# A four-layer tower on one core: dense experts in one stage, roots on GpSimd in another, four buffers in the expert loops

### What is the reference?

```
# layer 1, after a layer norm: 16 experts, 4 chosen, one shared expert
s = sigmoid(x @ gate_w.T);  chosen = top4(s + gate_b)
w = s[chosen] / sum(s[chosen]) * 2.5
y = sum over chosen e of  w_e * ((silu(x @ G_e) * (x @ U_e)) @ D_e)
h += y + (silu(x @ G_s) * (x @ U_s)) @ D_s          # G, U: 256 x 128, D: 128 x 256

# layer 3, after a layer norm: weights rounded to -1, 0, 1 by their mean magnitude
g = gelu(x @ Q(W_fc).T)                             # 1024 wide
h += layernorm(g, ln_w, ln_b) @ Q(W_proj).T         # (g - mean) / sqrt(var + eps)
```

### What was edited?

Layer 1's expert stage becomes `stage_moe_dense`: every expert works on every token, chunk by chunk, and a token's weight is zero for experts that it did not choose. The norm and the choice for chunk k + 1 are done in six parts between the experts of chunk k. In `stage_moe`, still used for layers 0 and 2, the row and result buffers go from two to four, the sync queue only loads, and ScalarE's queue stores. In the ternary stage both roots go from ScalarE (square root, then a reciprocal on VectorE) to GpSimd, as an addition of eps and a power of -0.5.

```diff
@@ class Norm
+            def root(self, e, k, power, r=0):
+                e.wait_ge(self.var_ready, k + 1)
+                e.tensor_tensor(self.rstd[r][:, :], self.mv[r][:, :, 1], eps[0:TP, 0:self.n], ALU.add).then_inc(self.rstd_made, 1)
+                e.wait_ge(self.rstd_made, k + 1)
+                e.tensor_tensor(self.sd[r][:, :], self.rstd[r][:, :], power[:, 0:self.n], ALU.pow).then_inc(self.sd_ready, 1)
...
@@ stage_moe
-            xs = [st.sb(f"xs{r}", [P, 2, D]) for r in range(2)]
+            xs = [st.sb(f"xs{r}", [P, 2, D]) for r in range(4)]
-            ys = [st.sb(f"ys{r}", [P, 2, D]) for r in range(2)]
+            ys = [st.sb(f"ys{r}", [P, 2, D]) for r in range(4)]
...
@@ scalar
+                    with e.Fori(0, NPR // 4 - 1) as i:
+                        for m in range(4):
+                            turn(4 * i + m + 2, m % 2)
+                            middle(4 * i + m + 2, m % 2)
+                            turned(4 * i + m + 1, 1 - m % 2)
+                            store(4 * i + m, m)
...
@@ sync
-                    with e.Fori(0, NPR // 2 - 1) as i:
-                        for r in range(2):
-                            e.wait_ge(tr_ready, KB * NCH + 2 * i + r + 1)
-                            load(2 * i + r + 2, r)
-                            store(2 * i + r, r)
+                    for m in range(4):
+                        load(m, m)
+                    with e.Fori(0, NPR // 4 - 1) as i:
+                        for m in range(4):
+                            e.wait_ge(tr_ready, KB * NCH + 4 * i + m + 1)
+                            load(4 * i + m + 4, m)
...
+        def stage_moe_dense(n_ffn, loads, NE, shared, NHB, kind):
...
+            def pieces(prep, k, r, nxt, x):
+                if nxt and x - POS + 1 in range(6):      # POS = 2
+                    prep(k + 1, 1 - r, x - POS + 1)
...
+                @block.tensor
+                    def gate_up(k, r, x):
+                        for b in range(NHB):
+                            n = x * NHB + b
+                            slot = (r * NG_ + n) % 2
+                            e.wait_ge(h_made, k * NG_ + n + 1)
+                            for g in range(1 if relu else 2):
+                                w0 = n * P if relu else (2 * x + g) * P
+                                for kb in range(KB):
+                                    m = e.matmul(gu[slot][g][:, 0:CW], FW1[:, kb, w0:w0 + P], xT[r][:, kb, :],
+                                                 start=kb == 0, stop=kb == KB - 1)
+                            m.then_inc(gu_ready, 1)
...
+                        for j in range(CT):              # down(k, r, x)
+                            y = py[j][:, 0:D]
+                            e.wait_ge(y_used, (k * NY + x) * CT + j + 1)
+                            for b in range(NHB):
+                                m = e.matmul(y, hb[(r * NX + x) % 2][b][:, TP * j:TP * j + TP], FW2[:, x * NHB + b, :],
+                                             start=b == 0, stop=b == NHB - 1)
+                            m.then_inc(y_ready, 1)
...
+                    def body(k, r, nxt):
+                        e.wait_ge(x_ready, KB * k + 2)
+                        for x in range(NX):
+                            pieces(prep, k, r, nxt, x)
+                            gate_up(k, r, x)
+                            if x:
+                                down(k, r, x - 1)
+                        for x in range(NX - 1, NY):
+                            down(k, r, x)
...
+                @block.vector
+                    def accumulate(k, r, x):
+                        for j in range(CT):
+                            if x == 0:
+                                m = e.tensor_scalar(ya[r][:, j, :], y, C[r][:, j, 0:1], None, ALU.mult)
+                            else:
+                                m = e.scalar_tensor_tensor(out=ya[r][:, j, :], in0=y, scalar=C[r][:, j, x:x + 1],
+                                                           in1=ya[r][:, j, :], op0=ALU.mult, op1=ALU.add)
+                            m.then_inc(y_used, 1)
+                    def body(k, r, nxt):
+                        for x in range(NX):
+                            pieces(prep, k, r, nxt, x)
+                            e.wait_ge(sg_ready, n + 1)
+                            e.tensor_tensor(hb[(r * NX + x) % 2][0][:, :], sg[slot][:, :], gu[slot][1][:, 0:CW],
+                                            ALU.mult).then_inc(h_made, 1)
+                            if x:
+                                accumulate(k, r, x - 1)
+                        for x in range(NX - 1, NY):
+                            accumulate(k, r, x)
...
@@ stage_ternary
-                        e.reciprocal(frs[:, :], fsd[:, :]).then_inc(own, 1)
-                        e.wait_ge(own, OWN * t + 2)
...
-                    def root(t):
-                        e.wait_ge(v_ready, t + 1)
-                        e.activation(fsd[:, :], fmv[:, 1:2], ACT.Sqrt, bias=eps[0:TP, :]).then_inc(s_ready, 1)
...
+                @block.gpsimd
+                    def root(t):
+                        e.wait_ge(v_ready, t + 1)
+                        e.tensor_tensor(fve[:, :], fmv[:, 1:2], eps[0:TP, :], ALU.add).then_inc(e_ready, 1)
+                        e.wait_ge(e_ready, t + 1)
+                        e.tensor_tensor(frs[:, :], fve[:, :], power[:, :], ALU.pow).then_inc(s_ready, 1)
...
-        stage_moe(1, NL1, 16, 1, 1, "sigmoid")
+        stage_moe_dense(1, NL1, 16, 1, 1, "sigmoid")
```

More of the change, by code:

```diff
@@ L224, in vector_apply, with vector_scaled @@
                                         self.rstd[r][:, j:j + 1], ALU.subtract, ALU.mult)
+                i.then_inc(self.xn_ready, 1)
+            def root(self, e, k, power, r=0):
[3 more added lines that the diff above has]
+                e.tensor_tensor(self.sd[r][:, :], self.rstd[r][:, :], power[:, 0:self.n], ALU.pow).then_inc(self.sd_ready, 1)
+            def vector_scaled(self, e, k, r=0):
+                self.vector_stats(e, k)
+                e.wait_ge(self.sd_ready, k + 1)
+                e.wait_ge(self.tr_ready, self.signals * k + 1)
+                for j in range(self.n):
+                    i = e.tensor_scalar(self.xn[r][:, j, :], H[:, self.n * k + j, :], self.mv[r][:, j, 0:1],
+                                        self.sd[r][:, j:j + 1], ALU.subtract, ALU.mult)
                 i.then_inc(self.xn_ready, 1)
@@ L1553, in stage_moe @@
             sy_used = st.sem("sy_used")
-            xs_loaded = [st.sem(f"xs_loaded{r}") for r in range(2)]
-            ys_stored = [st.sem(f"ys_stored{r}") for r in range(2)]
+            xs_loaded = [st.sem(f"xs_loaded{r}") for r in range(4)]
+            ys_stored = [st.sem(f"ys_stored{r}") for r in range(4)]
             gu_ready = st.sem("gu_ready")
@@ L1732, in turned, with leave @@
                         e.tensor_copy(hT[r][:, :, :, :].rearrange("p g b t -> p (g b t)"), bk[HTB[r]][:, 0:2 * SLOTS]).then_inc(ht_used, 1)
-                    def leave(n, r, i):
+                    def leave(n, m, i):
                         e.wait_ge(y_ready, 2 + n + 1)
-                        e.wait_ge(ys_stored[r], 16 * i + 1)
-                        e.tensor_copy(ys[r][:, :, :].rearrange("p a b -> p (a b)"), bk[YB[r]][:, :]).then_inc(y_used, 1)
+                        e.wait_ge(ys_stored[m], 16 * i + 1)
+                        e.tensor_copy(ys[m][:, :, :].rearrange("p a b -> p (a b)"), bk[YB[m % 2]][:, :]).then_inc(y_used, 1)
                     hidden(0, 0)
@@ L1741, in _ @@
                     turned(0, 0)
-                    with e.Fori(0, NPR // 2 - 1) as i:
[L1743 to L1751, removed]
+                    with e.Fori(0, NPR // 4 - 1) as i:
+                        for m in range(4):
+                            leave(4 * i + m, m, i)
+                            hidden(4 * i + m + 2, m % 2)
+                            turned(4 * i + m + 1, 1 - m % 2)
+                    last = NPR // 4 - 1
+                    for m in range(4):
+                        leave(4 * last + m, m, last)
+                        if m < 2:
+                            hidden(4 * last + m + 2, m % 2)
+                        if m < 3:
+                            turned(4 * last + m + 1, 1 - m % 2)
                     added = 0
@@ L1827, in _, with store @@
                     turned(0, 0)
[L1828 to L1835, removed]
+                    def store(n, m):
+                        e.wait_ge(y_used, 2 + n + 1)
+                        e.dma_start(YSD[bass.ds(n * 2 * SLOTS, 2 * SLOTS), :].rearrange("(g p) d -> p g d", p=SLOTS), ys[m][:, :, :])\
+                            .then_inc(ys_stored[m], 16)
+                    with e.Fori(0, NPR // 4 - 1) as i:
+                        for m in range(4):
+                            turn(4 * i + m + 2, m % 2)
+                            middle(4 * i + m + 2, m % 2)
+                            turned(4 * i + m + 1, 1 - m % 2)
```

(97 more changed lines are left out.)

222 lines of the change are left out of this document (added).

### What did one profiled run look like?

How to read it: one execution, slowest core, us unless ns; L and a number is a source line. 1 busy time by engine, 2 the same in 40 slices (tenths; PEclk the granted TensorE clock), 3 DMA queues, 4 the chain that set the end, 5 groups by cost and what they waited for, 6 DMA issues and landing times. The chain is left out here.

```text
span 3812.8 us, 49846 instructions
## 1 busy us (share of the span) xinstructions
PE 2414.6 (63%) x12544; PEld 1330.9 (35%) x12545; DVE 1828.6 (48%) x4920; ACT 1043.6 (27%) x1924; POOL 674.2 (18%) x559
## 2 busy tenths in 40 slices
PE   5577768666265777776426650463497357778697
PEld 3233335444143233323314430342265223333354
DVE  2566645521245777775501113596322436666543
ACT  2244432211011333333101100112122123444375
POOL 0000000230402333332440017133400300000100
PEclk9799978788677678777658875686599678999898
DMA  7411230022256011011122223200111361111000
GB/s 227 98 45 47 52 129 0 32 72 72 69 151 137 23 34 34 26 30 34 40 73 67 72 67 80 89 0 18 53 55 55 93 160 31 41 44 33 11 0 22
DMA packets 191088, 230.36 MB, mean 60 GB/s; under 512 B 30358, under 2 KB 169286, under 8 KB 189958
## 3 DMA queue, kind: packets, MB, share of 16 engines
q1 hardware_dynamic: 163334, 195.37, 18.3%
q0 software_dynamic: 27648, 33.86, 3.3%
HBM read 127.10 MB, written 101.85 MB: 60 GB/s over the span
## 5 line engine op out<-in xcount | busy, mean ns | idle before, releaser
L1008 ACT ACTIVATE stage_E<-stage_S 128x513 f32<-128x513 f32 x800 | 469.7, 599 | 712.5 <-PE stage_S L844 367.1
L787 PE MATMUL stage_slot<-stage_KS,stage_QS 120*128 120x256 bf16 (+2 forms) x1280 | 423.5, 348 | 297.0 <-DMA stage_KS<-k_stacks 122.9
L919 DVE TENSOR_REDUCE stage_mx<-stage_slot 128x1 f32<-128x512 f32 (+2 forms) x768 | 362.7, 510 | 143.6 <-PE stage_slot L787 133.7
L787 PEld LDWEIGHTS stage_slot<-stage_KS,stage_QS 120*128 120x128 bf16 x1280 | 127.4, 103 | 623.3 <-DVE stage_mx L919 206.8
L844 PE MATMUL stage_S<-stage_QS,stage_KS 128*128 128x257 bf16 (+1 forms) x1536 | 325.5, 305 | 17.7 <-ACT stage_E L1008 13.6
L2023 POOL DMA_INDIRECT stage_XN<-y_slots,stage_pos x144 | 166.8, 1158 | 740.4 <-DMA y_slots<-stage_ys 697.4
L763 PE MATMUL stage_AV<-stage_E,stage_VG 128*32 128x257 f32 (+1 forms) x3072 | 284.2, 459 | 16.7 <-ACT stage_E L1008 13.4
L915 DVE CUSTOM_DVE_ANT_0 stage_scr<-stage_slot,stage_G 128x257 f32<-128x257 f32 (+1 forms) x512 | 205.8, 423 | 82.5 <-PE stage_slot L787 73.1
L1956 PE MATMUL stage_bk<-FW,stage_xT 128*128 x672 | 236.2, 502 | 11.2 <-issue 10.2
L283 PE MATMUL stage_tr<-ident,stage_ln_xn 114*128 114x114 f32 x144 | 32.9, 407 | 320.0 <-DVE stage_ln_xn L223 320.0
L1737 DVE COPY stage_ys<-stage_bk 128x512 f32<-128x512 f32 x84 | 58.1, 692 | 340.5 <-PE stage_bk L1983 340.5
(11 more groups left out here) (268 smaller groups left out, 3762.4 us busy)
## 6 DMA issues: line engine op xcount, KB each, us to landing
stage_xs<-x_slots SPq DMA_DIRECT2D x84, 256.0 KB, 2.7
y_slots<-stage_ys SPq DMA_DIRECT2D x84, 256.0 KB, 2.2
q_stacks<-stage_part SPq DMA_DIRECT2D x72, 256.5 KB, 5.6
k_stacks<-stage_part SPq DMA_DIRECT2D x72, 256.5 KB, 6.7
stage_QS<-q_stacks SPq DMA_DIRECT2D x48, 384.8 KB, 4.1
stage_KS<-k_stacks SPq DMA_DIRECT2D x48, 384.8 KB, 5.1
stage_VG<-v_rows SPq DMA_DIRECT2D x48, 256.0 KB
v_rows<-stage_vs SPq DMA_DIRECT2D x48, 228.0 KB
```

The source lines that it names most:

```text
L787: e.matmul(ps[0:qn, 0:hw], QS[r1][0:RP, j, q0:q0 + qn], KS[r1][0:RP, j, h0:h0 + hw], start=True, stop=True).then_inc(slot_ready, 1)
L919: e.tensor_reduce(mx[0:qn, i, j, h:h + 1], ps[0:qn, 0:hw], AX.X, ALU.max)\
L1008: e.activation(E[(r * NC + c) % 2 * GH + j][0:cn, :], S2[(r * N2 + s) % 2][0:cn, W0:W0 + T], ACT.Exp, scale=HD ** -0.5).then_inc(e_ready, 1)
```

### How long did it take before?

| | |
|---|---|
| time, median of 3 runs | 3851.25 us (3847.36 to 3859.68) |
| profiled execution's own time | 3814.85 us |
| its span | 3812.8 us |
| PE busy | 2414.6 us (63%) |
| DVE busy | 1828.6 us (48%) |
| ACT busy | 1043.6 us (27%) |
| POOL busy | 674.2 us (18%) |
| mean granted TensorE clock | 0.800 |
| HBM read, written | 127.10 MB, 101.85 MB |

### Did it help?

New time over old: 0.945, so faster.

| | before | after |
|---|---|---|
| median | 3855.47 us (3847.36 to 3865.26, 4 runs) | 3642.24 us (3635.95 to 3655.7, 4 runs) |
| ratio | | 0.945, 95% interval 0.941 to 0.949 |
| profiled execution's own time, its span | 3814.85, 3812.8 us | 3655.7, 3653.7 us |
| mean granted clock | 0.800 | 0.823 |

The kernel is 213 us faster. The profiled execution before lies 41 us under its median and the one after 13 over, so the spans differ by 159 only: the stages that the change leaves alone took some 44 us longer in the profiled execution after. What the change did is therefore read stage by stage.

What follows compares the result with a forecast made beforehand. Each changed stage was judged by what bounds it in the trace: PE's products in the dense stage, waits or PE elsewhere. The gains gave 3851 - 123 - 48 - 4 - 8 = 3668 us, between 3610 and 3740.

Steps and rivals of the forecast that it cites:

- The dense stage: Second expert stage (layer 1): run dense, without scatter, slots or gather, it takes 457 us instead of 580, 123 less.
- The matmul prices: Dense second expert stage: 342-column matmul about 0.60 us, 256-column 0.46; 3.8 us per expert and chunk, 385 us in all.
- the exposed norm and choice of experts: Dense second expert stage: serial on VectorE and ScalarE, not all hidden behind two experts; estimated 12 us per chunk, 72 in all.
- The buffers in layer 0's loop: First expert stage: four buffers and a second queue remove PE's wait for rows, 38 us; with the clock's 10, 48 us.
- a higher clock: First expert stage's loop, at a clock of 0.86: a busier PE should hold a higher clock, 10 us more gain.
- Layer 2's loop: Third expert stage's loop: PE already busy 118 of 127 us at clock 1.00, so 4 us gain at most likely.
- The ternary stage: Ternary loop: taking the root and its table loads from ScalarE shortens PE's 10.7 us wait for normalised rows; perhaps 8 us.
- The way to end slower: Dense stage: PE granted half the clock, 385 us become 770, stage 842, kernel about 4,050; slower overall given 0.03.

### Why was the prediction right, and where it was not?

The forecast was 3668 us, 3610 to 3740, and the time is 3642: right in direction and range, by terms of which two were too small and one was far too large.

The main cause is that layer 1's experts no longer scatter rows to DRAM and gather them back. The stage fell from 579 to 409 us; with the dense stage as the only change the kernel took 3680 us, a ratio of 0.957. With the scatter and the gather left out of the kernel before, and every matmul kept, the sparse stage took 413 us in one run: 88 us went ahead of its loop of pairs and 75 behind it. The extra products of the dense stage, PE busy 387 us instead of 246, fill the time in which PE had waited in the loop and stood idle during the norm, the choice and the additions, and they run at a clock of 0.98 instead of 0.71.

- *The dense stage, 123 us of gain forecast, 170 measured.* The matmul prices, taken from rows of the ternary loop, held nearly: an expert takes 3.60 us per chunk in most of the stage, 3.8 forecast, so 102 of them would fill 367 us instead of 385 (PE's 387 us busy hold the preparation's matmuls and a slower first chunk as well). The mis-sized term is the exposed norm and choice of experts: 72 us forecast as an estimate, about 42 left beside the products (409 - 367). Split in six parts between experts they hide almost wholly: PE waits 10.7 us for late additions and 12.6 for norms in all, 8.5 of them ahead of the first chunk.
- *The buffers in layer 0's loop, 48 us forecast, 12 measured; this step failed.* The forecast took the 37.6 us that PE waited for rows as time that would go, and added 10 for a higher clock. The rows came in time, but a second wait of nearly the same length had run beside the first: the hidden rows are copied, then a register is loaded with the row of the expert's weights, and the product starts 1.1 us after the copy. PE's waits in the loop fell from 55.4 to 45.4 us only, and the clock, forecast to rise, stayed at 0.86. With those register loads moved ahead of the wait for the hidden rows, and the four buffers kept, the loop fell to 115 us at 0.97. With the loads moved and two buffers on one queue, it took 189 us in one run, against 179 with the loads behind that wait: PE waited for rows again, and stood 22.1 us in all ahead of the down products besides, against 10.5 in the kernel before. The buffers and the second queue were not tried apart.
- *Layer 2's loop, 4 us forecast, 5 measured.* The forecast read 118 busy of 127 us, but that row covers only part of the loop (497 of 720 matmul instructions). Over the whole loop PE was busy for 176 of 190 us, so the conclusion holds: there was little to gain, and early register loads gained nothing there either (187 us against 185).
- *The ternary stage, 8 us forecast, 16 measured.* The cause was right: PE waited for rows whose root stood behind other work on ScalarE. The mis-sized term is that wait. The row used, 10.7 us, is the wait of the matmuls and counts from the modelled end of the matmul ahead; that of the weight load for the same rows was 23.2 us, and 18 of these went. ScalarE's busy time fell from 130 to 75 us, and 46 of these 55 us are the 36 table loads that went. The Trainium skill, in "ScalarE: Activation LUTs", section "What ACT_TABLE_LOAD costs", gives a load about 1283 ns and a drain of about 1380 ns with it. The trace before agrees on the load, 1.28 us, twice a tile; on the drain it does not: the load starts 0.02 us after the function ahead of it, and the Gelu 0.01 us after the load's end (3643.28 + 1.28 to 3644.57).
- *The way to end slower, a dense stage that is granted half the clock, did not come.* The stage was granted 0.98, and 1.00 from 23 us after its start on, with PE busy 370 of 385 us.

Too little for the dense stage and the roots (47 + 8) and too much for the buffers (36) cancelled to 19 of the 26 us by which the forecast was high, so that it came this near is partly luck; the other 7 are less than the spread of the four runs, 20 us.

### What carries over to other kernels?

Before a wait is counted as gain, ask what ends next behind it in the same pass. Here two waits ran side by side in the first expert loop: without the wait for rows this loop of 179 us lost 12 us, and with the register loads moved ahead of the second wait as well another 52, the clock's part included. A value that a matmul needs in a register is best loaded ahead of a wait in which the engine would stand anyway: with four buffers that saved the 52 us, with two buffers, where the wait for rows comes earlier in the pass and the later wait is already over, it saved nothing. Giving every token all 17 experts instead of 5 was faster than moving its rows to and from DRAM: the moves took 166 us of the stage, and the products ran nearly without gaps beside the norm, the choice and the additions.

### What did the runs show of the hardware?

- The granted clock is a second gain or loss on top of a wait. In the first expert loop of the kernel after, PE stood 1.7 us ahead of a pair's down products at a clock of 0.86, and its 432 instructions took 117.6 us; with the register loads moved up and that gap at 0.7 us they took 94.9 at 0.97, so 23 of the loop's 52 us came from the clock. The Trainium skill, in "TensorE: Matmul & The Clock Gate", section "Loop structure matters more than you think", says that the loop nest decides whether matmuls stay warm, that is, at the full clock; the traces agree, as the same 432 instructions had 0.86 in one order of the loop and 0.97 in the other.
- A register load between a semaphore and a matmul shows only as "issue" in the waits: about 1 us here (1.12 us from the copy's end to the product, 0.14 with the load moved ahead of the wait).
- GpSimd's power of a 114x1 tile took 0.55 us, after an addition of 0.19; VectorE waited 0.9 to 1.0 us for the pair of them; in the steady part of the ternary loop PE had no idle time from it.
